# Attention rows on one core: gated and x transposes in a bank of their own, six value buffers, experts split after the choice, fillers in four early steps

### What is the reference?

```python
# x: 16 rows of 128 tokens, 64 channels
xn = layernorm(layernorm(x))                       # outer and inner norm
q, k, v = xn @ Wq, xn @ Wk, xn @ Wv                # 8 heads of 16
attn = softmax((q * 16 ** -0.5) @ k.T - max)       # per row and head, 128 x 128
out = (attn @ v) * sigmoid(xn @ Wg + bg)           # gated
t = x + out @ Wo + bo                              # x after attention
tn = layernorm(t)
logits = mean(tn over all tokens) @ Wr + br        # one routing for all 2048 tokens
w = softmax of the top 2 of softmax(capped softmax(logits))
y = sum over the 2 chosen experts of w * (gelu(tn @ W1 + b1) @ W2 + b2)
result = t + layernorm(y + tn) * gamma + beta
```

### What was edited?

The bank that was used only at the end of the loop (now `B_TURN`) takes the transposed gated rows and the x transposes; the q transposes of rows 13 to 15 go to the projection's bank, which then holds no projection any more. `v_aug` gets six buffers, and GpSimd clears six. The waits on TensorE for these banks are written with a count of what was issued (`drained`): the last use must have been read. In steps 3 to 6 four fillers into the scores' bank stand behind a wait for the maxima and ahead of the q transposes. W1 is no longer split for all eight experts in steps 6 to 10; VectorE splits the two chosen ones after the choice, and the first half of each `fc1` waits for the high part alone. One of VectorE's waits for the cleared buffers stands earlier within step 1, and a wait for the last q copy stands ahead of the fillers between the last rows.

```diff
+V_BUFS = 6
...
+Q_FREE = 13
...
+UT_LATE = 4
...
-W1_HIGH_AT, W1_LOW_AT = 6, 7
...
-        w1_split = sb("w1_split", [2 * DIM, 2, EXPERTS, HID], F16)
...
-        v_aug = sb("v_aug", [TOK, 4, HEADS, VCOLS])
+        v_aug = sb("v_aug", [TOK, V_BUFS, HEADS, VCOLS])
...
-        B_PROJ, B_TQK, B_S1, B_S2, B_U, B_UT = 0, 1, 2, 4, 6, 7
-        single = {b: ctx.enter_context(nc.psum_tensor(f"bank{b}", [128, 512], F32)) for b in (B_PROJ, B_TQK)}
+        B_PROJ, B_TURN, B_S1, B_S2, B_U, B_UT = 0, 1, 2, 4, 6, 7
+        single = {b: ctx.enter_context(nc.psum_tensor(f"bank{b}", [128, 512], F32)) for b in (B_PROJ, B_TURN)}
...
-        ogt_p = bank[B_PROJ][:, 0:TOK]
+        ogt_p = bank[B_TURN][:, 0:TOK]
...
+        tq2_free_p = bank[B_PROJ][:, 0:256].bitcast(F16).rearrange("c (p t) -> c p t", p=4)
...
-        x_tp_p = bank[B_U][:, 0:256].bitcast(F16).rearrange("c (s t) -> c s t", s=CHUNK)
+        x_tp_p = bank[B_TURN][:, 128:384].bitcast(F16).rearrange("c (s t) -> c s t", s=CHUNK)
...
-        mean_p = bank[B_TQK][0:DIM, 0:1]
+        mean_p = bank[B_TURN][0:DIM, 0:1]
...
-                if s >= 4:
-                    act.wait_ge(pv_done, s - 3)
-                nc.scalar.activation(v_aug[:, b, :, 0:HD],
+                if s >= V_BUFS:
+                    act.wait_ge(pv_done, s - V_BUFS + 1)
+                nc.scalar.activation(v_aug[:, s % V_BUFS, :, 0:HD],
...
                 nc.scalar.activation(og_t[:, b, :], ogt_p, ACT.Copy).then_inc(ogt_copied, 1)
-            def high_w1(e):
-                act.wait_ge(ld["w1"], 16)
-                nc.scalar.activation(w1_split[:, 0, e:e + 2], w1_in[:, e:e + 2, :], ACT.Copy, scale=WSCALE).then_inc(w1_hi_ok, 1)
...
-                if 0 <= t - W1_HIGH_AT < EXPERTS // 2:
-                    high_w1(2 * (t - W1_HIGH_AT))
...
                     dve.wait_ge(s2_done, s - 1)
-                nc.vector.tensor_copy(q2_t[:, b], tq2_p).then_inc(tq2_copied, 1)
+                nc.vector.tensor_copy(q2_t[:, b], tq2_free_p if s >= Q_FREE else tq2_p).then_inc(tq2_copied, 1)
...
-            def low_w1(e):
-                dve.wait_ge(w1_hi_ok, e // 2 + 1)
-                nc.vector.scalar_tensor_tensor(out=w1_split[:, 1, e:e + 2], in0=w1_in[:, e:e + 2, :], scalar=WSCALE,
-                                               in1=w1_split[:, 0, e:e + 2], op0=ALU.mult,
-                                               op1=ALU.subtract).then_inc(w1_split_ok, 1)
             moments(0)
...
+                if t == 1:
+                    dve.wait_ge(buffers_ok, 1)
...
-                if t == 1:
-                    dve.wait_ge(buffers_ok, 1)
-                if 0 <= t - W1_LOW_AT < EXPERTS // 2:
-                    low_w1(2 * (t - W1_LOW_AT))
...
-                if live(t - U_LATE):
-                    gate_outputs(t - U_LATE)
+                if live(t - UT_LATE):
+                    gate_outputs(t - UT_LATE)
...
-            dve.wait_ge(w1_split_ok, EXPERTS // 2)
+            dve.wait_ge(ld["w1"], 16)
...
-                nc.vector.tensor_copy(w1_sel[:, j], w1_split[:, :, bass.ds(expert[j], 1), :].rearrange(
-                    "c l e f -> c l (e f)")).then_inc(w1_sel_ok, 1)
+                picked = w1_in[:, bass.ds(expert[j], 1), :].rearrange("c e f -> c (e f)")
+                nc.vector.tensor_scalar(w1_sel[:, j, 0, :], picked, WSCALE, None, ALU.mult).then_inc(w1_hi_ok, 1)
+                dve.wait_ge(w1_hi_ok, j + 1)
+                nc.vector.scalar_tensor_tensor(out=w1_sel[:, j, 1, :], in0=picked, scalar=WSCALE, in1=w1_sel[:, j, 0, :],
+                                               op0=ALU.mult, op1=ALU.subtract).then_inc(w1_lo_ok, 1)
...
-                if live(t - U_LATE):
-                    divide(t - U_LATE)
+                if live(t - UT_LATE):
+                    divide(t - UT_LATE)
...
         def _(pe):
+            issued = {"x": 0, "u": 0, "y": 0, "turned": 0, "gated": 0, "q": 0}
+            def drained(name, signal):
+                if issued[name] > 0:
+                    pe.wait_ge(signal, issued[name])
             def transpose_x(c):
...
                 pe.wait_ge(x_split_ok, c + 1)
-                if c > 0:
-                    pe.wait_ge(x_t_ok, c)
-                if TRANSPOSE_AT[c] > U_LATE:
-                    pe.wait_ge(u_copied, TRANSPOSE_AT[c] - U_LATE)
-                if TRANSPOSE_AT[c] > OUT_LATE:
-                    pe.wait_ge(t_ok, TRANSPOSE_AT[c] - OUT_LATE)
+                drained("x", x_t_ok)
+                drained("gated", ogt_copied)
+                issued["x"] += 1
                 first, end = GROUPS[c]
...
-                if s > GATED_LATE:
-                    pe.wait_ge(ogt_copied, s - GATED_LATE)
...
                 pe.wait_ge(max_done, s + 1)
-                if s > 0:
-                    pe.wait_ge(tq2_copied, s)
-                if s > 1:
-                    pe.wait_ge(ut_read, s - 1)
+                drained("q", tq2_copied)
+                if s < Q_FREE:
+                    drained("turned", ut_read)
+                elif s == Q_FREE:
+                    pe.wait_ge(proj_copied, ROWS)
+                issued["q"] += 1
                 for p in range(4):
-                    last = nc.tensor.transpose(tq2_p[:, p, :], pair(b, 0, p), ident16[:, :])
+                    last = nc.tensor.transpose((tq2_free_p if s >= Q_FREE else tq2_p)[:, p, :], pair(b, 0, p), ident16[:, :])
                 last.then_inc(tq2_done, 1)
...
-                b = s % 4
+                b = s % V_BUFS
                 pe.wait_ge(exp_done, s + 1)
                 pe.wait_ge(proj_copied, s + 1)
-                pe.wait_ge(x_t_ok, sum(at <= s + U_LATE for at in TRANSPOSE_AT))
-                if s > 0:
-                    pe.wait_ge(u_copied, s)
-                if s > 2:
-                    pe.wait_ge(t_ok, s - 2)
+                drained("u", u_copied)
+                drained("y", t_ok)
+                issued["u"] += 1
                 for a in range(2):
...
                 pe.wait_ge(u_copied, s + 1)
-                pe.wait_ge(tq2_copied, min(s + 2, ROWS))
-                if s == ROWS - 1:
-                    pe.wait_ge(ut_read, s)
+                drained("turned", ut_read)
+                drained("q", tq2_copied)
+                issued["turned"] += 1
                 for a in range(2):
...
                 pe.wait_ge(og_ok, s + 1)
-                pe.wait_ge(proj_copied, min(s + GATED_LATE + 1, ROWS))
-                if s > 0:
-                    pe.wait_ge(ogt_copied, s)
+                drained("gated", ogt_copied)
+                drained("x", x_t_ok)
+                issued["gated"] += 1
                 nc.tensor.transpose(ogt_p, og[:, s % 4, :], ident[:, :]).then_inc(ogt_done, 1)
...
                 pe.wait_ge(ogt_copied, s + 1)
-                pe.wait_ge(u_copied, min(s + 3, ROWS))
-                if s > 0:
-                    pe.wait_ge(t_ok, s)
+                drained("u", u_copied)
+                drained("y", t_ok)
+                issued["y"] += 1
                 nc.tensor.matmul(y_p, og_t[:, s % 2, :], wo, start=True, stop=True).then_inc(wo_done, 1)
...
-            def filler(count):
+            def filler(count, target=B_S2):
                 for _ in range(count):
-                    nc.tensor.matmul(bank[B_S2 + 1][:, 0:256], ident16[:, :], ones[:, :].bitcast(F16), start=True, stop=True)
+                    nc.tensor.matmul(bank[target][:, 0:256], ident16[:, :], ones[:, :].bitcast(F16), start=True, stop=True)
...
-                stay_warm(bank[B_TQK][:, 0:256], ones[:, :].bitcast(F16), 1)
+                pe.wait_ge(tq2_copied, ROWS)
+                stay_warm(bank[B_PROJ][:, 0:256], ones[:, :].bitcast(F16), 1)
...
+                if t == 20:
...
+                elif t <= 6:
+                    pe.wait_ge(max_done, t - S1_LATE)
+                    filler(4, B_S1)
...
-                if live(t - U_LATE):
-                    transpose_outputs(t - U_LATE)
+                if live(t - UT_LATE):
+                    transpose_outputs(t - UT_LATE)
...
-                    if c == 0:
-                        pe.wait_ge(w1_sel_ok, j + 1)
...
+                        if c == 0:
+                            pe.wait_ge(w1_lo_ok if part else w1_hi_ok, j + 1)
```

More of the change, by code:

```diff
@@ L205, in metaformer_kernel @@
         fold_ok, w_folded, w_hi_ok, w_lo_ok = sem("fold_ok"), sem("w_folded"), sem("w_hi_ok"), sem("w_lo_ok")
-        w1_hi_ok, w1_split_ok = sem("w1_hi_ok"), sem("w1_split_ok")
+        w1_hi_ok, w1_lo_ok = sem("w1_hi_ok"), sem("w1_lo_ok")
         mv_ok, rstd_ok, centered_ok, xn_ok = sem("mv_ok"), sem("rstd_ok"), sem("centered_ok"), sem("xn_ok")
@@ L227, in metaformer_kernel @@
         shares_ok, shares_done, shares_b_ok = sem("shares_ok"), sem("shares_done"), sem("shares_b_ok")
-        w1_sel_ok, b1_sel_ok, w2_sel_ok = sem("w1_sel_ok"), sem("b1_sel_ok"), sem("w2_sel_ok")
+        b1_sel_ok, w2_sel_ok = sem("b1_sel_ok"), sem("w2_sel_ok")
```

### Where does the old version spend its time?

One profiled execution on the slowest core, in us unless ns is written; L12 is line 12 of the kernel. 1 busy time (PEld: TensorE's weight loads), 2 busy tenths in 40 slices (PEclk: granted clock), 3 DMA queues, 4 the chain that ended last, 5 costly groups with the idle time before them and its releaser, 6 DMA issues.

```text
span 103.0 us, 2827 instructions
## 1 busy us (share of the span) xinstructions
PE 81.3 (79%) x922; PEld 53.9 (52%) x922; DVE 64.2 (62%) x237; ACT 66.6 (65%) x157; POOL 61.3 (60%) x116
## 2 busy tenths in 40 slices
PE   2979764799877789888898888889998999999200
PEld 1626432266535546554564545555886665889100
DVE  0557397974664777797666785773284632477971
ACT  4146475639698999988898894667243678445430
POOL 5731969841445463665378664553546944998960
PEclk9999996555899999999999999999996559999955
DMA  2587452358052254145522556000000000000121
GB/s 74 151 254 265 84 108 42 75 112 98 1 101 58 54 102 94 36 84 102 108 52 50 102 102 96 16 0 10 0 0 0 6 0 0 0 0 0 51 88 65
DMA packets 18716, 6.79 MB, mean 66 GB/s; under 512 B 17232, under 2 KB 18128, under 8 KB 18704
## 3 DMA queue, kind: packets, MB, share of 16 engines
q1 hardware_dynamic: 18336, 6.21, 28.3%
q10 hardware_dynamic: 368, 0.43, 1.4%
HBM read 1.91 MB, written 0.52 MB: 24 GB/s over the span
## 4 chain that ended last, share of the span: by engine, by line
PE 60%; DVE 12%; POOL 10%; issue 9%; ACT 5%; POOLq 1%; DVEq 0%; ACTq 0%
PE bank L955 10%; PE bank L926 6%; PE bank L965 6%; PE bank L1010 5%; PE banks L913 5%; PE banks L938 4%; POOL rstd L717 4%; PE bank L974 4%; PE bank L1100 4%; PE banks L1010 3%; PE bank L899 3%; PE bank L902 3%; DVE stack L511 2%; PE bank L983 2%; PE banks L1088 2%
## 5 line engine op out<-in xcount | busy, mean ns | idle before, releaser
L511 DVE TENSOR_REDUCE stack<-banks 128x8 f16<-128x1024 f32 x16 | 19.4, 1211 | 0.1
L347 ACT ACTIVATE prob<-banks 128x1024 f32<-128x1024 f32 x16 | 16.4, 1022 | 2.4 <-PE banks L938 2.0
L779 POOL TENSOR_TENSOR stack<-qkg,stack 128x256 f16<-128x256 f32 x16 | 11.0, 688 | 10.9 <-ACT qkg L326 10.7
L789 POOL TENSOR_TENSOR og<-og,rden 128x128 f32<-128x128 f32 x16 | 6.4, 403 | 14.7 <-DVE og L529 14.7
L717 POOL TENSOR_TENSOR rstd<-rstd,neg_half 128x4 f32<-128x4 f32 (+1 forms) x13 | 13.0, 998 | 1.1
L519 DVE COPY q_t<-bank 128x512 f16<-128x512 f16 x16 | 6.8, 425 | 9.3 <-PE bank L926 9.3
L955 PE MATMUL bank<-prob,v_aug 128*32 128x128 f32 x256 | 10.9, 291 | 0.2 <-ACT prob L347 0.2
L324 ACT ACTIVATE stack<-bank 128x512 f16<-128x512 f32 x16 | 9.5, 593 | 1.1 <-PE bank L902 1.1
L926 PE MATMUL bank<-ident,stack 128*128 128x128 f16 x64 | 6.8, 234 | 3.3 <-DVE stack L511 2.1
L926 PEld LDWEIGHTS bank<-ident,stack 128*128 128x128 f16 x64 | 4.4, 104 | 9.6 <-issue 5.8
L974 PE MATMUL bank<-ident,og 128*128 128x128 f32 x16 | 4.9, 306 | 5.3 <-issue 4.8
(11 more groups left out here) (121 smaller groups left out, 187.5 us busy)
## 6 DMA issues: line engine op xcount, KB each, us to landing
w_in<-in_w SPq DMA_DIRECT2D x1, 512.0 KB, 4.3
out<-res SPq DMA_DIRECT2D x3, 128.0 KB, 1.8
x_all<-in_x SPq DMA_DIRECT2D x2, 128.0 KB, 2.3
x_all<-in_x SPq DMA_DIRECT2D x1, 256.0 KB, 3.3
w_in<-in_w SPq DMA_DIRECT2D x1, 256.0 KB, 4.5
b_b<-in_b SPq DMA_DIRECT2D x1, 256.0 KB, 4.6
qk_t<-stack SPq DMA_TRANSPOSE x16, 3.1
vectors_b<-in_vectors ACTq DMA_DIRECT2D x1, 160.0 KB, 3.6
```

Of the source, the lines that this page charges most:

```text
L347: nc.scalar.activation(prob[:, s % 2], s2_both_p, ACT.Exp, scale=HD ** -0.5).then_inc(exp_done, 1)
L511: nc.vector.tensor_reduce(q[:, :, :, SHIFT], s1_both_p, AX, ALU.max, negate=True).then_inc(max_done, 1)
L779: nc.gpsimd.tensor_tensor(stack_slots(b, 2, 0), qkg[:, b, 0:2 * INNER].rearrange("t (a h c) -> t a h c", a=2, h=HEADS), stack_slots(b, 0, ...
```

### What were the times without the change?

| what | value |
|---|---|
| median of 3 runs | 104.1 us (104.01 to 105.14) |
| the profiled execution's own time | 104.83 us |
| its span, from the first to the last instruction | 103.0 us |
| mean granted TensorE clock | 0.894 |
| busy: TensorE, ScalarE, VectorE, GpSimd | 81.3, 66.6, 64.2, 61.3 us |
| share of the chain that ended last: TensorE | 60% |
| the sixteen rows' loop, first projection to last gated transpose | 7.8 to 74.4 us |

### Faster or slower?

The edit saved 5.1% of the run time.

| | before | after |
|---|---|---|
| median of four runs each, us | 104.53 (104.01 to 105.14) | 99.07 (98.90 to 99.93) |
| profiled execution, us | 104.83 | 98.90 |
| its span, us | 103.0 | 96.8 |
| TensorE busy, us | 81.3 | 81.7 |
| mean granted clock | 0.894 | 0.941 |

The ratio is 0.949, with a 95% interval of 0.941 to 0.958. Medians here hold every run; the ratios leave out runs over 1.5% above the fastest run of the same kernel. TensorE is busy for as long as before, in 6.2 us less span. The execution itself got 5.9 us shorter, since what lies around the span grew from 1.8 to 2.1 us.

A forecast was written before the change was run, and what follows sets the result against it. TensorE bounds each 3.27 us main step: 2.82 us of matmuls and a 0.44 us hole. Terms 5.3 + 0.5 + 0.8 - 0.3 - 0.6 - 0.3 = 5.4 us gained, from median 104.1 to 98.7 us, range 97.1 to 101.0.

The forecast's parts named there:

- The holes: TensorE idle ahead of the gated transpose, steps 5 to 15: 0.50 us plus 4.78 us go, together 5.3 us.
- The thin cover: Main step: VectorE's read of the outputs, 0.98 us, is just covered by 0.97 us of TensorE work; no cost counted.
- The rival in which VectorE's read or the copy of u takes the hole's place: Either comes 0.15 us later than TensorE wants in eleven steps: 1.6 us, time 100.4 us; chance 0.12.
- The last rows: q transposes of rows 13 to 15 no longer wait for VectorE's read: twice 0.37 us plus 0.1, 0.8 us gained.
- The splits: Routing stage at the end: splitting only the chosen experts there loses 0.3 us, between 0.1 and 0.7.
- Neither sets the step there, so I count no gain: Steps 6 to 10: ScalarE and VectorE each lose four split instructions, but neither bounds the step; gain 0.
- the cost of 0.7 us: Routing stage: the splits' price, instead of 0.3, if VectorE's subtraction waits for GpSimd's b2 copies to end.
- Fillers and clock: Steps 3 to 6: fillers cost 2.54 us, earlier clock returns 1.9; net 0.6 lost, bounds 0.9 gained to 2.2 lost.
- they can't keep the clock up: Clock falls at about 16.3 us, first filler can't start before 17.05; fillers can only bring the clock back sooner.
- rival 1: Clock stays up through steps 3 to 6: fillers gain 0.9 instead of losing 0.6, time 97.2 us; chance 0.14.
- step 5's 0.5 us: The hole ahead of the gated transpose in step 5, where the trace names the values' copy: 0.50 us, to go.
- The clock at the end: Expert matmuls: the clock's rise may no longer come as they begin; 0 to about 1.3 us lost, taken at 0.3.

The follow-up runs named there:

- the two kernels with one edit each: Changed kernel with four value buffers: 101.36 us, ratio 0.965; changed kernel with gated transposes back in the projection's bank: 99.61 us, ratio 0.946.

### Why was the prediction right?

98.7 us was forecast and 99.07 measured. Against the profiled execution it was 99.4 and 98.90. By the stretches of the table the sum is too small by 0.45 us at the start and 0.5 at the end and too large by 0.15 in the last rows. Of the 0.8 us that this makes in the span, 0.3 went into the time around it, and the median before came out at 104.53, not 104.1. So the closeness of the two medians is in part luck: eight more runs of the changed kernel had a median of 99.95 and lay between 97.75 and 101.6.

**The holes, 5.3 us: right.** For the nine steps from the q transposes of row 3 to those of row 12 its terms are 4.78 - 0.44 + 0.51 (the x transposes) = 4.85 us, and 4.85 were measured. Inside this small things cancel: the gated transpose takes 0.26 us for 0.30 in each step, one step lost 0.25 us to a turn, and in step 7 the output transposes waited 0.20 us for the copy of u. That both ends of the hole had to go is shown by the two kernels with one edit each.

**The thin cover, at 0: right.** The rival in which VectorE's read or the copy of u takes the hole's place did not come in the steps of 2.79 us. The copy of u does come late when only one edit is made (0.26 us with four buffers).

**The last rows, 0.8 us: right**, 0.77 measured by undoing that part alone.

**The splits, -0.3: a gain instead.** At the end they cost 0.1 us. The step "Neither sets the step there, so I count no gain" was wrong by about 0.9 us: with a step of 2.79 us the splits come last in some steps. That gain lies inside the 4.85 us of the holes, which would not have come in full with the splits left in. L622 took 0.29 us at 78.28, beside GpSimd's L834, and 0.29 at 78.78, after it; so the subtraction did not wait for GpSimd's copies, and the cost of 0.7 us did not come. It was a copy on GpSimd that got longer, the second one, which began 0.02 us after the subtraction (the rows of these copies after and before: ns min/median/max):

```profile
L834 POOL COPY b_pick<-b_b x2: 239/304/368, 78.1 to 78.3; 128x64 f32 x2
```

```profile
L846 POOL COPY b_pick<-b_b x2: 241/242/242, 84.4 to 84.6; 128x64 f32 x2
```

It took 0.37 us in each of the eleven profiles with the subtraction, and 0.24 in the two in which VectorE only copies there. The rule of the Trainium skill, "SBUF — State Buffer", section "SBUF: two separate sides", has the one that starts first block the other for its whole instruction. The rows agree with it in direction, against GpSimd; the copy got only 0.13 us longer beside a subtraction of 0.29, and spans on GpSimd are rough.

**Fillers and clock, -0.6: several outcomes, from one execution to the next.** The step "they can't keep the clock up" holds in the second profile of the changed kernel, where the clock falls ahead of the first filler. In that execution the early rows lost 1.3 + 0.5 = 1.8 us, the prediction's bound being 2.2. In the first profile the clock stayed up, rival 1's condition, but it had come up 7 us late: the first maxima came 1.1 us later than before, at 16.84, and of step 5's 0.5 us only 0.35 was left at the q transposes of row 3: 0.15 lost. The kernel with all experts split, whose edit acts from step 6 on, shows the rival with the usual start (first filler, q transposes of row 3):

```profile
17.00 0.61 PE L1017 MATMUL banks<-ones,ident 128*128 128x256 f16 x4 [1.36 <-DVE stack L514]
...
27.71 0.39 PE L931 MATMUL bank<-ident,stack 128*128 128x128 f16 x4
```

Its clock is at 1.00 from 6.02 to 74.28 us, and row 3 comes 1.34 us earlier than before, 0.84 beyond step 5's hole: the rival's price of 0.9. The kernel without fillers is there at 26.40 even so. Of the six profiles with the four fillers behind the wait the clock fell between 16 and 22 us in four, in the fifth it had come up late; of the five with fillers ahead of the wait it fell in none, and the mean clock of all 28 runs was 0.937 or above. (The chain from 17.05 to 26.28 us, with its 6.5 us at the low clock, holds eleven groups, not ten.)

**The clock at the end, -0.3: nothing.** From the last shifted scores to the end of the span it is 33.4 us for 33.3, with the splits' 0.1 in it.

**What no step had:** the turned stack. It takes 3.1 us, and 3.7 to 5.4 beside a packet of code. The scores waited 0.7 us for it in the first profile (0.33 of this for a turn of 3.1 us in a step of 2.28), up to 1.9 in others, 0.2 before. Whether the step of 3.27 us would have covered a slow turn is not shown, since no turn of the main rows met such a packet there.

### What carries over to other kernels?

Where a copy waits for a reader and the reader's engine waits for the copy, look for both ends: here either edit alone left a third of the hole, as a smaller wait or on the engine next door. A filler has to stand ahead of the wait whose idle time it is to fill; behind it, it makes the path longer, and it did not keep the clock up in four of six profiles here. When a step gets shorter, ask of each transfer in it how long it takes at its worst, and not in the median: here a turn of 3.1 us, or of 4 to 5 beside a packet of code, became the next wait.

### What was not expected of the hardware?

- In the main rows a packet of the instruction queue 0.6 to 2.4 us after the issue of a transposing DMA goes with 3.7 to 5.4 us for it instead of 3.1, but for two turns at the edges of that range. Where the packets fall moves with the length of the engines' programs: 28 more matmuls in TensorE's moved them by 0.7 to 1.8 us against the turns. Why so small a packet holds the transposes up this long stays open.
- The view of the granted clock prints 1.00 for the time ahead of the first entry of the trace's record. In the first profile after, this hides that TensorE ran at the low clock until 13.77 us (one projection matmul 0.63 us at 12.52, 0.38 at 14.91). Why the clock came up 7 us later than in the other profiles stays open.
- The same kernel came out up to 3.9 us apart (97.75 to 101.6 us). The clock falls at 17 us in some executions and not in others, which is part of it; the parts were not told apart.
